# One column layout for both parts of an edge sort in a graph transformer layer

## The diff under test

The first part now has 12 groups and 132 columns. Of each bucket only its full chunks of the first 12 groups are counted there; a bucket's rest goes to the bucket's first column of the second part, which the other 20 groups fill up. Both parts together take 416 + 24 = 440 columns. A group of the first part so has two column ranges per bucket (`STEPS_A = 2 * TILES`), and the results of the first 12 groups are held (`GSW`, `GSP` have 8 slots instead of 2) and placed a second time, into the second part's columns, beside its odd groups (`late_columns`, `place_late`). ScalarE makes all one-hot lanes of the second part, in place without `LD`; VectorE made every fourth before. The projection steps have 58 pairs in 12 steps instead of 72. The diff, cut:

```diff
-    GA = NG // QS4
-    COLS_A = GA * GC + TILES - 1
-    COLS = COLS_A + (NG - GA) * GC + TILES - 1
+    SA = 3
+    GA = SA * GS
+    COLS_A = -(-(GA * GC * P - TILES * (P - 1)) // P)
+    COLS = EK + TILES - 1
+    STEPS_A, STEPS_B = 2 * TILES, TILES
+    WIDE_A, WIDE_B = GA * STEPS_A, (NG - GA) * STEPS_B
...
-        GSW = sb("GSW", [P, 2, P])
-        GSP = sb("GSP", [P, 2, P])
+        GSW = sb("GSW", [P, GA // 2 + 2, P])
+        GSP = sb("GSP", [P, GA // 2 + 2, P])
...
-        EL_AFTER, LB_AFTER, ED_AFTER, BID_AFTER = 6, 8, 9, 12
+        EL_AFTER, LB_AFTER, ED_AFTER, BID_AFTER = (6, 6, 8), (7, 7, 9), (9, 11, 14), 16
...
-        A_PAIRS, B_PAIRS = 6, 7
-        B_FIRST = PAIRS_A + A_PAIRS * PAIRS
+        B_PAIRS = 7
+        B_FIRST = COLS // 2 - 12 - B_PAIRS * PAIRS
         def a_at(i):
-            return PAIRS_A + A_PAIRS * i
+            return PAIRS_A + (B_FIRST - PAIRS_A) * i // PAIRS
...
+        PIECES = ((0, WIDE_A // 2), (WIDE_A // 2, WIDE_A), (WIDE_A, WIDE))
+        def held(G):
+            return G // 2 if G < GA else GA // 2 + G // 2 % 2
...
-            def lanes(G, last):
+            def lanes(G):
                 if before(G) >= 0:
                     act.wait_ge(grp_done, before(G) + 1)
-                if last is not None:
-                    act.wait_ge(oi_ready[last % 4], last // 4 + 1)
+                into = buffer_of(OIA, OIB, G)
                 for k in range(GC):
-                    ins = act.activation(LD[:, k, :], iota[:, :], ACT.Abs, scale=-1.0, bias=LANE[:, G * GC + k:G * GC + k + 1])
+                    ins = act.activation(into[:, k, :], iota[:, :], ACT.Abs, scale=-1.0, bias=LANE[:, G * GC + k:G * GC + k + 1])
                 chain.link(ins)
-                act.activation(buffer_of(OIA, OIB, G), LD[:, :, :], ACT.Relu, scale=-1.0, bias=ones[:, 0:1]).then_inc(oi_ready[G % 4], 1)
+                act.activation(into, into, ACT.Relu, scale=-1.0, bias=ones[:, 0:1]).then_inc(oi_ready[G % 4], 1)
...
-                if G % 4 != 3:
-                    lanes(G, last)
-                    last = G
+                lanes(G)
...
             def pair_columns(G):
-                j, (lo, hi) = G // 2 % 2, span_of(G)
-                dve.wait_ge(placed[j], G // 4)
-                V.tensor_scalar(OJ[:, j, lo:hi], iota_c[:, lo:hi], JPAIR[:, G // 2:G // 2 + 1], None, ALU.is_equal).then_inc(oj_ready[j], 1)
+                if G < GA:
+                    columns_of(G, G // 2 % 2, 0, COLS_A, G // 4)
+                else:
+                    columns_of(G, 1, COLS_A, COLS, GA // 4 + (G - GA) // 2)
+            def late_columns(m):
+                columns_of(2 * m, 0, COLS_A, COLS, GA // 4 + m)
...
                     local_columns(G + 1)
-                    if (G + 1) % 4 == 3:
-                        edge_lanes(G + 1)
                     edge_weights(G + 1)
                 if G % 2:
                     pair_columns(G - 1)
+                elif n < GA:
+                    late_columns(n // 2)
...
                 if n and G % 2 == 0:
                     place(G - 2)
+                elif n % 2 and n < GA:
+                    place_late(n // 2)
                 pairs(upto(n), upto(n + 1))
```

More of the change, by code:

```diff
@@ L41, in gps_layer_program @@
     QS4, CQ = SETS // 2, 2 * CH
-    assert CQ <= P and CH <= P // 2 and QS4 * TILES <= 512 and 2 * SETS * TILES + 2 * TILES <= 512 and NG // 2 * TILES <= 512
+    assert CQ <= P and CH <= P // 2 and QS4 * TILES <= 512 and 2 * SETS * TILES + 2 * TILES <= 512
     HAND = 6
@@ L54, in gps_layer_program @@
     LATER = NG - GA
-    assert GA == 8 and GA == 2 * GS and COLS_A % 2 == 0 and COLS % 2 == 0 and COLS <= 512
+    assert GA % 4 == 0 and COLS_A % HAND == 0 and COLS % 2 == 0 and COLS <= 512
+    assert WIDE_A // 2 <= 512 and WIDE_B <= 512
     VE = P + HH
@@ L135, in gps_layer_program @@
         SPI, SLI, SIX = (arena(6144 + k * COLS, COLS).bitcast(i32) for k in (2, 3, 4))
-        assert EE_AT + 2 * NG * TILES <= 2016 and 6144 + 5 * COLS <= 8464 and RC * C <= 4608
+        assert EK + 4 * WIDE + 2 * COLS + 2 * SETS * TILES <= 8464 and 6144 + 5 * COLS <= 8464 and RC * C <= 4608
         scope = ctx.enter_context(ExitStack())
@@ L181, in gps_layer_program @@
         DC = sb("DC", [P, SETS, TILES])
-        DD = sb("DD", [P, SETS, TILES])
+        DCA = sb("DCA", [P, SA, TILES])
+        DD = sb("DD", [P, SETS - SA, TILES])
+        L2 = sb("L2", [P, SA, 2, TILES])
+        D2 = sb("D2", [P, SA, 2, TILES])
+        CBF = sb("CBF", [P, 1, TILES])
+        BW = sb("BW", [P, 1])
         NBI = sb("NBI", [P, 2, TILES], i32)
@@ L405, in gps_layer_program @@
         assert P + W_PS <= 512
-        A_PAIRS, B_PAIRS = 6, 7
-        B_FIRST = PAIRS_A + A_PAIRS * PAIRS
-        assert B_FIRST + B_PAIRS * PAIRS + 12 <= COLS // 2
+        B_PAIRS = 7
+        B_FIRST = COLS // 2 - 12 - B_PAIRS * PAIRS
         def a_at(i):
-            return PAIRS_A + A_PAIRS * i
+            return PAIRS_A + (B_FIRST - PAIRS_A) * i // PAIRS
+        assert all(a_at(i + 1) - a_at(i) >= 4 for i in range(PAIRS))
         def b_at(i):
@@ L451, in upto, with piece_bank @@
             return PAIRS_A * n // LATER
-        def span_of(G):
-            return (0, COLS_A) if G < GA else (COLS_A, COLS)
+        PIECES = ((0, WIDE_A // 2), (WIDE_A // 2, WIDE_A), (WIDE_A, WIDE))
+        def piece_bank(n, k):
+            return bank[6 + (3 * n + k) % 2]
+        def held(G):
+            return G // 2 if G < GA else GA // 2 + G // 2 % 2
         def pair_bank(pair):
@@ L608, in _, with spread_rows @@
             pool.wait_ge(dd_ready, 1)
[L609 to L612, removed]
+            def spread_rows(n, m, sets, width, lo, hi):
+                shape = [P // 2, sets, GS, width]
+                first_chunk = PLACE[0:P // 2, :, 0:1].rearrange("p (o j) k -> p o j k", o=1).to_broadcast(shape)
+                pool.tensor_tensor(EE[0:P // 2, n, lo:hi].rearrange("p (s j b) -> p s j b", s=sets, j=GS),
+                                   m.rearrange("p s (o b) -> p s o b", o=1).to_broadcast(shape),
                                    first_chunk, ALU.mult).then_inc(ee_ready, 1)
+            for n, (first, later) in enumerate(((L2, LOFF[0:P // 2, SA:SETS, :]), (D2, DD[0:P // 2, :, :]))):
+                spread_rows(n, first[0:P // 2, :, :, :].rearrange("p s h b -> p s (h b)"), SA, STEPS_A, 0, WIDE_A)
+                spread_rows(n, later, SETS - SA, STEPS_B, WIDE_A, WIDE)
             pool.wait_ge(w_in, WEIGHTS_IN)
@@ L722, in _ @@
                 xg_tile(t)
[L723 to L727, removed]
+                for k, (lo, hi) in enumerate(PIECES):
+                    if t == LB_AFTER[k]:
+                        act.wait_ge(el_done, k + 1)
+                        act.copy(LB[:, lo:hi], piece_bank(0, k)[:, 0:hi - lo]).then_inc(lb_ready, 1)
             xg_evacuate(TILES - 2)
@@ L734, in _ @@
             act.wait_ge(lanes_ready, 1)
-            def lanes(G, last):
+            def lanes(G):
                 if before(G) >= 0:
                     act.wait_ge(grp_done, before(G) + 1)
-                if last is not None:
-                    act.wait_ge(oi_ready[last % 4], last // 4 + 1)
+                into = buffer_of(OIA, OIB, G)
                 for k in range(GC):
-                    ins = act.activation(LD[:, k, :], iota[:, :], ACT.Abs, scale=-1.0, bias=LANE[:, G * GC + k:G * GC + k + 1])
+                    ins = act.activation(into[:, k, :], iota[:, :], ACT.Abs, scale=-1.0, bias=LANE[:, G * GC + k:G * GC + k + 1])
                 chain.link(ins)
-                act.activation(buffer_of(OIA, OIB, G), LD[:, :, :], ACT.Relu, scale=-1.0, bias=ones[:, 0:1]).then_inc(oi_ready[G % 4], 1)
+                act.activation(into, into, ACT.Relu, scale=-1.0, bias=ones[:, 0:1]).then_inc(oi_ready[G % 4], 1)
             def evacuate(G):
-                j, u = G // 2 % 2, G % 2
+                u = G % 2
                 act.wait_ge(grp_done, G + 1)
[L749 to L757, removed]
+                if G >= GA + 4:
+                    act.wait_ge(placed[1], GA // 4 + (G - GA) // 2 - 1)
+                act.copy(GSW[u * LC:(u + 1) * LC, held(G), :], bank[turn(G)][0:LC, 0:P])
+                act.copy(GSP[u * LC:(u + 1) * LC, held(G), :], bank[turn(G)][LC:2 * LC, 0:P]).then_inc(gs_ready[G // 2 % 2], 1)
+            lanes(4)
+            for G in range(0, GA, 2):
                 evacuate(G)
-            last = 6
+                evacuate(G + 1)
+                if G + 6 < GA:
+                    lanes(G + 6)
             for n in range(LATER):
@@ L977, in _ @@
             chain.mark(V.tensor_copy(flat2(F01I), bank[4][:, 0:NQ01]))
-            chain.mark(V.tensor_scalar(flat(NBF), bank[4][:, NQ01:NQ01 + 2 * TILES], float(P - 1), None, ALU.add))
+            for part, rounding in ((0, 0.0), (1, float(P - 1))):
+                chain.mark(V.tensor_scalar(NBF[:, part, :], bank[4][:, NQ01 + part * TILES:NQ01 + (part + 1) * TILES], rounding, None, ALU.add))
```

(101 more changed lines are left out.)

22 lines of the change are left out of this document (11 added, 11 removed).

## The program it belongs to

```python
def _L0_gnn_ref(X, edge_row, edge_col, edge_val, W, b):
    msgs = edge_val[:, None] * X[edge_col]
    h = jax.ops.segment_sum(msgs, edge_row, num_segments=N_NODES)
    return h @ W.T + b
...
xn = _layernorm(x, axis=-1)
x = x + _L0_gnn_ref(xn, src, dst, edge_weight, L0_gnn_W, L0_gnn_b) + _L0_mix_ref(xn[None], ...)[0]
x = x + _L0_ffn_ref(_layernorm(x, axis=-1)[None], ...)[0]
```

## Where the time went without the edit

| | before |
|---|---|
| median of 3 runs (lowest, highest) | 1049.17 us (1039.33, 1055.58) |
| the profiled execution's own time | 1047.58 us |
| its span in the trace | 1045.8 us |
| TensorE / VectorE busy | 828.4 us (79%) / 695.2 us (66%) |
| GpSimd / ScalarE busy | 602.2 us (58%) / 398.5 us (38%) |
| mean granted TensorE clock | 0.891 of full speed |

### One profiled run, no edit

One profiled execution on the slowest core, in us unless ns is written; L12 is line 12 of the kernel. 1 busy time (PEld: TensorE's weight loads), 2 busy tenths in 40 slices (PEclk: granted clock), 3 DMA queues, 4 the chain that ended last, 5 costly groups with the idle time before them and its releaser, 6 DMA issues.

```text
span 1045.8 us, 14217 instructions
## 1 busy us (share of the span) xinstructions
PE 828.4 (79%) x4394; PEld 665.3 (64%) x4394; DVE 695.2 (66%) x1999; ACT 398.5 (38%) x968; POOL 602.2 (58%) x650
## 2 busy tenths in 40 slices
PE   4997687887786578887696777776786778999997
PEld 4696576766674455555454556555565553999997
DVE  8777489788973354545445555767576677966785
ACT  2684363475451212231131323222232214766653
POOL 3865777777765666776666555656566510333342
PEclk9998788988998888988898888969788888999999
DMA  7110322222243333332323232323233520100000
GB/s 221 61 66 16 94 74 81 72 76 82 80 76 92 87 103 97 108 95 78 111 84 112 71 100 76 111 71 92 85 93 109 77 29 13 44 27 22 21 27 28
DMA packets 40146, 80.03 MB, mean 77 GB/s; under 512 B 10195, under 2 KB 22920, under 8 KB 40072
## 3 DMA queue, kind: packets, MB, share of 16 engines
q0 software_dynamic: 22272, 60.85, 22.1%
q1 hardware_dynamic: 17800, 18.29, 5.6%
HBM read 72.63 MB, written 6.48 MB: 76 GB/s over the span
## 4 chain that ended last, share of the span: by engine, by line
PE 36%; DVE 15%; another core or an unknown queue 12%; issue 9%; ACT 4%; DVEq 1%; POOLq 0%; POOL 0%
PE bank L1887 13%; PE bank L1683 8%; DVE X L1185 6%; PE bank L1731 4%; DVE ARENA L1173 2%; PE bank L1805 2%; PE bank L1535 1%; PE bank L1738 1%; PE bank L1856 1%; PE bank L1651 1%; PE bank L1808 1%; PE bank L1746 1%; PE bank L1807 1%; DVE TX L1278 1%
## 5 line engine op out<-in xcount | busy, mean ns | idle before, releaser
L638 POOL DMA_INDIRECT ARENA<-xg_rows,ARENA x464 | 452.3, 975 | 245.3 <-issue 123.0
L1185 DVE TENSOR_TENSOR X<-bank,X 128x256 f32 x464 | 195.3, 421 | 268.1 <-PE bank L1683 108.9
L1683 PE MATMUL bank<-ARENA 128*128 128x256 f32 x928 | 267.5, 430 | 101.1 <-DVE X L1185 88.3
L1683 PEld LDWEIGHTS bank<-ARENA 128*128 128x128 f32 x928 | 185.9, 212 | 157.7 <-DVE X L1185 84.8
L1173 DVE TENSOR_SCALAR ARENA<-iota,ARENA 128x128 f32<-128x128 f32 x464 | 163.7, 358 | 0.1
L1651 PE MATMUL bank<-OIA,ASA 128*128 128x128 f32 x728 | 99.1, 300 | 11.8 <-issue 5.8
L1651 PEld LDWEIGHTS bank<-OIA,ASA 128*128 128x128 f32 x728 | 97.1, 217 | 17.6 <-issue 12.4
L742 ACT ACTIVATE LD<-iota,LANE 128x128 f32<-128x128 f32 x260 | 78.1, 388 | 3.6 <-PE bank L1651 3.3
L912 ACT ACTIVATE HF<-bank,FB 128x256 f32<-128x256 f32 (+1 forms) x104 | 49.7, 478 | 39.3 <-PE bank L1887 35.5
L670 POOL TENSOR_TENSOR RS<-VE,mhalf 128x1 f32<-128x1 f32 x25 | 15.5, 621 | 82.4 <-DVE VE L1488 82.4
L1805 PE MATMUL bank<-W,HS 128*128 128x256 f32 x100 | 37.0, 505 | 32.4 <-ACT HS L836 31.7
(11 more groups left out here) (285 smaller groups left out, 1566.2 us busy)
## 6 DMA issues: line engine op xcount, KB each, us to landing
ARENA<-xg_rows,ARENA POOLq DMA_INDIRECT x464
FW1A<-in_exp_w SPq DMA_DIRECT2D x8, 512.0 KB
xg_rows<-XGS SPq DMA_DIRECT2D x12, 256.0 KB, 2.1
out<-YO SPq DMA_DIRECT2D x24, 128.0 KB, 1.7
X<-in_x SPq DMA_DIRECT2D x1, 1664.0 KB, 12.7
X<-in_x SPq DMA_DIRECT2D x1, 1536.0 KB, 8.3
FW<-in_exp_w SPq DMA_DIRECT2D x2, 512.0 KB, 4.5
QKVW<-in_qkv_wT SPq DMA_DIRECT2D x1, 768.0 KB
```

The costliest lines, as they stand in the source:

```text
L638: pool.indirect_dma_start(RING[:, at, :], None, xg_dram, bass.IndirectOffsetOnAxis(ap=SIX[:, c:c + 1], axis=0)).then_inc(gathered[at // HA ...
L1185: V.tensor_tensor(xt, pair_bank(pair)[:, half * C:(half + 1) * C], xt, ALU.add).then_inc(x_added, 1)
L1683: ins = T.matmul(pair_bank(pair)[:, u * C:(u + 1) * C], SEL[:, t % 2 * HAND + k, :], RING[:, h * HAND + k, :], start=True, stop=True)
```

## Forecast, written ahead of the run

The prediction took the gathering and adding of sorted 128-edge chunks, from 99 to about 850 us, to bound the kernel. Its terms, 22 - 16 - 33 = -27 us, led from 1049 to 1022 us, range 1003 to 1045.

## Timing with the edit

Slower: a run takes 0.52% more time than it did.

| | before | after |
|---|---|---|
| median of 34 runs (lowest, highest) | 1045.34 us (1033.8, 1059.45) | 1051.05 us (1040.92, 1064.91) |
| the profiled execution's own time | 1047.58 us | 1051.76 us |
| its span in the trace | 1045.8 us | 1050.0 us |
| VectorE / GpSimd busy | 695.2 / 602.2 us | 679.7 / 582.4 us |
| TensorE / ScalarE busy | 828.4 / 398.5 us | 820.8 / 421.5 us |

The ratio of after to before is 1.0052, 95% interval 1.0030 to 1.0073: half a per cent slower, where 1022 us was predicted. VectorE, GpSimd and TensorE all have less to do, and the time has not followed.

The account below looks back on a forecast made before the run.

Parts of the forecast that it names:

- The start of the first stage: Ahead of the first stage: two more early ranks and larger bucket tables on VectorE delay its start by an estimated 3 us.
- Four more groups in the first stage: First stage, twelve groups instead of eight: two groups take 9.45 us, so four more cost 19 us.
- The second stage, 16 us shorter: Second stage: 20 groups of about 10.3 us, 206 us, instead of 24 of 9.25 us; 16 us less.
- The third stage, 33 us shorter: Second part's gathers, 308 instead of 336: 28 fewer give 35 us at the 1.25 us pitch; 33 us taken.
- The sum: Whole kernel: first gather 22 us later, second stage 16 and third 33 us shorter; -27 us, 1049 to 1022 us.
- The likely error: Whole kernel: second stage not shortened, first stage costing 27 us, third giving back only 15 us; 1061 us, no separate chance.

## Afterwards

### Why the prediction was wrong

The kernel sorts a first part of its groups (first stage, from the first group's product to the first gather), sorts the rest while it gathers the first part's chunks (second stage, to the second part's first gather), and gathers the second part's chunks beside the projections (third stage).

The main cause: the four groups moved ahead of the first gather, and the wider tables they need, let the gathers start 34.8 us later (133.9 us instead of 99.2), and the second stage, which was to give 16 us of it back, stayed as long as it was (222.2 us instead of 221.9); the 28 gathers fewer in the third stage give back 29.9 us. With these gathers left out of the kernel before, and its start untouched, it ran at 0.971 (0.963 to 0.979) of its time.

Point by point:

- **The start of the first stage.** Put at 3 us late; it is 9.35 us. VectorE works out the two column ranges with more operations before its first rank (36.25 us instead of 32.47), so that TensorE stands 4.7 us instead of 1.1 at the ranks. TensorE then has 12 rank products of either kind instead of 8 (7.7 us, 5.0 before) and tables and bucket counts of 6.8 us instead of 4.1, all in line with the transforms of the features. The forecast named the ranks and the larger tables and gave neither a row.
- **Four more groups in the first stage.** Put at 19 us, twice the 9.45 us that two groups took; measured 25.4 us. The pitch was read from one pair of groups in which TensorE ran at full clock: its odd group's products took 3.17 us at a granted clock of 1.00. In the change three such pairs took 11.1, 12.8 and 11.1 us, with 4.80, 5.91 and 4.80 us for the odd group's products at 0.64, 0.50 and 0.64: 6.0 of the 6.5 us that the forecast was short. The kernel before's next pair already had 4.80 us at 0.64. That the change makes a pair's table columns between two groups does not show as a cost: with the gathers issued 12 columns ahead, which leaves the first stage as in the change, a pair at full clock took 9.45 us.
- **The second stage, 16 us shorter.** This step failed: it measured 0.25 us longer. The forecast took the old length of a group, 9.25 us, added what VectorE would have to do more for each (by its own terms to 10.1 us, not 10.3) and counted 20 groups. So it let VectorE's work set the length. VectorE did get less to do, 157.0 us in 222 us instead of 177.6, but its waits before the additions grew from 39.7 to 60.9 us. Of these 21.2 us, 18.1 are pauses whose end the profile ascribes to nothing it names (15.2 us before, 33.3 us after); the waits ended by TensorE's products grew by 1.7 us only. GpSimd's own gathers, issue and products (190.9 us in a run in which it hardly waited, and 14 us from its last product to the second part's first gather) make about 205 us, so the forecast 206 us also left that engine no wait at all.
- **The third stage, 33 us shorter.** Right, with 29.9 us measured: 28 gathers at 1.07 us each, less than the 1.25 us that a gather and its issue take; the forecast had allowed for that. The kernel before with 28 columns left out ran 2 to 4 per cent faster.
- **The sum.** Forecast: 22 - 16 - 33 = -27 us. Measured in the two profiles: 34.8 + 0.2 - 29.9 - 0.9 = +4.2 us. The likely error was named as the way to the other side, to 1061 us: a second stage as long as before, which came, a first that costs 27 us, which cost 34.8, and a third that gives back only 15 us, which did not come. It was given too little weight. Of the 31 us between forecast and profiles the second stage makes 16, the start and the first stage 13, the third 3, and the rest takes 1 off.

What paces the second stage stays open. Runs of the change with work taken out, one execution each but for the 12 columns, show the pauses beside the stage:

| the change with | second stage, us | VectorE's unnamed pauses in it, us |
|---|---|---|
| nothing changed, two profiles | 222.2, 225.4 | 33.3, 35.6 |
| GpSimd's products cut from 1.59 to 0.30 us | 230.2 | 51.2 |
| the second placing left out (VectorE, TensorE) | 234.7 | 57.5 |
| selections of 8 columns (VectorE, some 7 us) | 231.3 | 53.9 |
| gathers of half the rows | 231.4 | 51.3 |
| gathers issued 12 columns ahead instead of 8 | 220.8 | 20.0 |
| 7 of 13 of TensorE's products of a group | 209.7 | 21.5 |

Where work was taken out of VectorE, GpSimd or the transfers, the pauses were 16 to 24 us longer and the stage did not shorten; so these runs do not clear the engines one by one, since what a cut saved may have gone into the pauses. TensorE's products cut took 20.9 us off its busy time (165.5 to 144.6 us) and 12 to 16 us off the stage, but the pauses fell by 12 to 14 us with it. That TensorE's program sets the pace is therefore indicated by one run and not shown.

Left open is also what causes the unnamed pauses, told below, and why they grew in the second stage.

### What to carry to other kernels

A resource that runs from a first event to the end is worth its start as much as its length: moving work ahead of the first gather costs its full time, whatever it saves per gather later. Where engines hand work round in a ring, the length of a round is not the sum of the busiest engine's work: look at how long that engine waits before the change, at what ends the waits, and ask whether the saved work was on the side it waits for. When a cut does not shorten a stage, look whether its waits grew before calling the engine free. A pitch read from one turn of a loop holds at the clock of that turn; read the next turn and its granted clock too.

### What the runs showed of the hardware

GpSimd's time for a gather hardly depends on its rows: 0.95 us with 128 rows and 0.90 us with 64, each followed by 0.30 us of issue.

A comparison on VectorE over 8 columns took 0.292 us on average, over 128 columns 0.347 us: narrowing an instruction of this size saves little. In the kernel before the same comparison over 128 columns took 0.384 us.

TensorE's clock is part of what a pitch means: the 26 products recorded of a group took 3.06 to 3.17 us at a granted clock of 1.00 and 5.91 us at 0.50.

TensorE's records show work as done that other engines have not seen. In the run with GpSimd's products cut, the timeline of all engines around a pause:

```profile
198.85 3.06 PE L1695 MATMUL bank<-OIA,ASA 128*128 128x128 f32 x26
...
202.79 1.89 PE L1737 MATMUL bank<-ARENA 128*128 128x256 f32 x8
...
209.64 0.26 ACT L776 COPY GSW<-bank 64x128 f32<-64x128 f32 x1 [9.12 <-remote]
209.86 0.42 DVE L1225 TENSOR_TENSOR X<-bank,X 128x256 f32 x1 [6.27 <-remote]
...
209.99 0.94 POOL L665 DMA_INDIRECT ARENA<-xg_rows,ARENA  x1 [2.29 <-remote]
```

The group's products end at 201.9 us and the pairs' at 204.7 us by the records; ScalarE, VectorE and GpSimd, which wait for them, go on together only at 209.6 to 210.0 us, released by nothing that the profile names. The semaphore events in this trace put the signals of the group, of its placing and of the two pairs at 209.62, 209.68, 209.74 and 209.79 us, about 0.06 us apart, where the records have 0.9 to 1.0 us of products between each and the next. So most of these products had been done, and their signals came late and together. In the Trainium skill, the page Perfetto Trace Analysis (section Tensor Engine Instruction) says that the end of a matmul is an estimate by the profiler and not observed. The trace, with 5 to 8 us between a recorded end and its effect, does not contradict that, but an estimate of the ends alone would not bring the signals so close together. Why they came late no run here shows. VectorE's waits of this kind before its additions sum to 107.8 us in the whole kernel before and 106.9 us after: the change moved them, with 18.1 us more of them in the second stage, and did not make more of them.
